# First four tiles of a two-layer expert kernel: loaded, split and summed by chunks of the contraction, with the expert's number read from DRAM into a register

**Trace summary.** The page is one execution under the profiler, slowest core; times in us unless marked ns, Lnnn a source line. Parts: engine busy times, 40 slices in busy tenths (PEclk is TensorE's granted clock), DMA queues, the critical chain, the costliest instruction groups (busy, mean ns, idle before and its releaser), DMA issues.

```text
span 714.1 us, 9318 instructions
## 1 busy us (share of the span) xinstructions
PE 702.1 (98%) x3086; PEld 578.1 (81%) x3086; DVE 436.0 (61%) x588; ACT 327.3 (46%) x434; POOL 114.2 (16%) x150
## 2 busy tenths in 40 slices
PE   7999999999999999999999999999999999999996
PEld 4888888888888888888888888888888888887884
DVE  4434474556855568446784557755586555868657
ACT  5644454444534454443544444444445444543441
POOL 0130010002300032000410004100041000415102
PEclk9999999999999999999999999999999999999999
DMA  7534235353253532624335352543425433263301
GB/s 266 198 115 147 89 118 206 104 165 127 90 206 119 175 103 89 233 104 162 103 134 190 103 182 83 173 158 131 155 92 204 143 124 131 99 236 104 103 16 59
DMA packets 28752, 98.83 MB, mean 138 GB/s; under 512 B 3522, under 2 KB 3650, under 8 KB 27714
## 3 DMA queue, kind: packets, MB, share of 16 engines
q1 hardware_dynamic: 26210, 90.79, 37.0%
q0 software_dynamic: 2240, 7.34, 2.7%
q10 hardware_dynamic: 288, 0.52, 0.2%
HBM read 90.25 MB, written 8.39 MB: 138 GB/s over the span
## 4 chain that ended last, share of the span: by engine, by line
PE 94%; DVE 2%; ACT 1%; DMA 1%; POOL 1%; issue 1%; DVEq 0%; SPq 0%; POOLq 0%; ACTq 0%
PE h_bank L231 16%; PE h_bank L233 16%; PE h_bank L232 16%; PE row_bank L233 15%; PE row_bank L232 15%; PE row_bank L231 15%; DMA w_raw<-weights_dram 1%; DVE h_low L441 1%; ACT squares L417 0%; DVE result L479 0%; DVE rows L590 0%; POOL var_eps L683 0%; POOL rstd L686 0%; DVEq L456 0%; DVE w_low L435 0%
## 5 line engine op out<-in xcount | busy, mean ns | idle before, releaser
L435 DVE TENSOR_TENSOR w_low<-w_raw,w_high 128x1024 fp32r<-128x1024 f32 x126 | 155.0, 1230 | 156.7 <-ACT w_high L325 156.7
L325 ACT CAST w_high<-w_raw 128x1024 fp32r<-128x1024 f32 x126 | 132.8, 1054 | 157.5 <-PE row_bank L233 156.7
L231 PE MATMUL h_bank<-x_high,w_high 128*128 128x512 f32 x512 | 199.6, 390 | 4.0 <-DVE w_low L567 3.5
L233 PE MATMUL h_bank<-x_high,w_low 128*128 128x512 f32 x512 | 199.2, 389 | 0.0
L232 PE MATMUL h_bank<-x_low,w_high 128*128 128x512 f32 x512 | 199.2, 389 | 0.0
L231 PE MATMUL row_bank<-w_high,h_high 128*128 128x512 f32 x512 | 199.2, 389 | 0.0
L232 PE MATMUL row_bank<-w_low,h_high 128*128 128x512 f32 x512 | 199.2, 389 | 0.0
L233 PE MATMUL row_bank<-w_high,h_low 128*128 128x512 f32 x512 | 199.2, 389 | 0.0
L331 ACT ACTIVATE hidden<-h_bank,bias 128x512 f32<-128x512 f32 x128 | 88.4, 690 | 199.1 <-PE h_bank L233 199.1
L441 DVE TENSOR_TENSOR h_low<-hidden,h_high 128x512 fp32r<-128x512 f32 x128 | 92.8, 725 | 104.6 <-ACT h_high L334 104.4
L231 PEld LDWEIGHTS h_bank<-x_high,w_high 128*128 128x128 f32 x512 | 96.1, 188 | 25.6 <-DVE w_low L567 4.0
(11 more groups left out here) (50 smaller groups left out, 244.0 us busy)
## 6 DMA issues: line engine op xcount, KB each, us to landing
w_raw<-weights_dram SPq DMA_DIRECT2D x126, 512.0 KB, 3.3
x_residual<-x_rows_dram SPq DMA_DIRECT2D x8, 1024.0 KB, 6.0
x_raw<-xT_dram SPq DMA_DIRECT2D x30, 256.0 KB, 4.7
out_dram<-result POOLq DMA_DIRECT2D x28, 256.0 KB, 2.3
param<-params_dram SPq DMA_DIRECT2D x8, 768.0 KB, 7.9
w_raw<-weights_dram SPq DMA_DIRECT2D x4, 256.0 KB, 5.2
out_dram<-result SPq DMA_DIRECT2D x4, 256.0 KB, 2.0
x_raw<-xT_dram ACTq DMA_DIRECT2D x2, 256.0 KB, 3.4
```

What stands on the lines that cost most here:

```text
L231: pe.matmul(bank, s_high, m_high, start=first, stop=False)
L233: return pe.matmul(bank, s_low, m_high, start=False, stop=last)
L325: act.copy(w_high[:, slot if to is None else to, :], w_raw[:, slot, :]) \
L435: dve.tensor_tensor(w_low[:, to, :], w_raw[:, slot, :], as_f32(w_high[:, to, :]), ALU.subtract).then_inc(w_split, 1)
```

**Starting point.**

| what | value |
|---|---|
| time, median of 3 runs (lowest to highest) | 716.06 us (716.0 to 716.21) |
| time of the profiled execution, its span | 716.13 us, 714.1 us |
| TensorE busy | 702.1 us, 98% of the span, 3086 products |
| VectorE, ScalarE busy | 436.0 us (61%), 327.3 us (46%) |
| granted TensorE clock, mean | 0.998 |
| TensorE's chain in the span | 94% of the chain that ended last |
| TensorE's wait for the low part of tile 0 (longest) | 3.5 us |

**Computes.**

```python
h = gelu(einsum('bsh,bhi->bsi', x, Wi[expert]) + bi[expert])      # H = 512, I = 2048, exact gelu
o = einsum('bsi,bih->bsh', h, Wo[expert]) + bo[expert]
r = o + x
y = (r - mean(r)) * rsqrt(var(r) + 1e-12) * gamma[expert] + beta[expert]
# then each group of four columns of y is rotated by the batch's angles theta and phi
out0, out1 = y0 * cos(theta) + y1 * sin(theta), -y0 * sin(theta) + y1 * cos(theta)
out2, out3 = y2 * cos(phi) + y3 * sin(phi), -y2 * sin(phi) + y3 * cos(phi)
```

**Patch.** SyncE reads the first expert's number straight from DRAM into a register. The Wi parts of the first four tiles are loaded by chunks of the contraction, each one transfer for all four tiles with pieces of 512 bytes (chunk 0 is cut into tile 0 and tiles 1 to 3); the two later chunks of x lie between them, and the Wo parts of the four tiles follow. ScalarE and VectorE split chunk by chunk over the four tiles. TensorE sums the chunks 0 and 1 for all four tiles, the products with the rounded weights ahead of those with the rest, then the chunks 2 and 3 tile by tile; all four hidden tiles are summed ahead of the first row products, where before it was three. There are 11 warm-up products in place of 14. The rest of the first batch and the other seven batches are as they were.

```diff
--- before.py
+++ after.py
@@ -15,7 +15,7 @@
 P = 128
 LN_EPS = 1e-12
 RING = 4
-WARM_UPS = 14
+WARM_UPS = 11
 LAG = 2
 SPARES = 2
@@ -98,7 +98,8 @@
         residual_landed = sem("residual_landed")
         param_landed = sem("param_landed")
-        wi_landed = [sem(f"wi_landed{t}") for t in range(LAG)]
+        wi_landed = [sem(f"wi_landed{k}") for k in range(KC)]
+        first_landed = sem("first_landed")
         expert_landed = sem("expert_landed")
         bias_landed = sem("bias_landed")
         angle_landed = sem("angle_landed")
@@ -142,6 +143,9 @@
             return int(isinstance(b, int) and b == BATCHES - 1)
+        out_order = ((0,), (1, 2), (3,), ())
         def is_first(n):
             return isinstance(n, int) and n == 0
@@ -167,6 +171,8 @@
             def load_batch(b, last=False):
+                if is_first(b):
+                    sp.wait_ge(expert_landed, 16)
                 e = expert_of(b)
                 for t in range(TILES - RING):
                     if t == RING + 1:
@@ -193,23 +199,30 @@
                     sp.wait_ge(w_split, TILES * (b + 1) - RING + slot + 1)
                     load_tile(e_next, slot, slot)
+            e_first = sp.value_load(experts[0:1, 0:1], min_val=0, max_val=E - 1)
+            def load_chunk(k, first=0, count=RING, landed=None):
+                cols = slice(k * P, (k + 1) * P)
+                tiles = slice(first, first + count)
+                sp.dma_start(w_raw[:, tiles, cols],
+                             weights[e_first, tiles][:, :, cols].rearrange("t p c -> p t c")) \
+                    .then_inc(wi_landed[k] if landed is None else landed, 16)
+            def load_x(k):
+                sp.dma_start(x_raw[:, k, :], xT[0][:, k, :]).then_inc(x_landed[k], 16)
+            load_chunk(0, 0, 1, first_landed)
+            load_chunk(0, 1, RING - 1)
+            load_chunk(1)
+            load_x(2)
+            load_chunk(2)
+            load_x(3)
+            load_chunk(3)
             sp.dma_start(expert[:], experts).then_inc(expert_landed, 16)
-            sp.wait_ge(expert_landed, 16)
-            e_first = expert_of(0)
-            def load_part(t, part, landed):
-                sp.dma_start(w_raw[:, t, part], weights[e_first, t][:, part]).then_inc(landed, 16)
-            load_part(0, slice(0, WI), wi_landed[0])
-            for k in range(KC // 2, KC):
-                sp.dma_start(x_raw[:, k, :], xT[0][:, k, :]).then_inc(x_landed[k], 16)
             sp.dma_start(bias[:], biases).then_inc(bias_landed, 16)
-            for t in range(1, LAG):
-                load_part(t, slice(0, WI), wi_landed[t])
-            for t in range(LAG):
-                load_part(t, slice(WI, TILE_W), w_landed[t])
-            for slot in range(LAG, RING):
-                load_tile(e_first, slot, slot)
+            for t in range(RING):
+                sp.dma_start(w_raw[:, t, WI:], weights[e_first, t][:, WI:]).then_inc(w_landed[t], 16)
             sp.dma_start(angle[:], angles.to_broadcast([P, BATCHES * 2])).then_inc(angle_landed, 16)
             load_batch(0)
             with sp.Fori(1, BATCHES - 1) as b:
@@ -234,10 +247,7 @@
             def sum_hidden(b, t, slot, w_slot=None):
                 w_slot = slot if w_slot is None else w_slot
-                if is_first(b) and isinstance(t, int) and t < LAG:
-                    pe.wait_ge(wi_split, t + 1)
-                else:
-                    pe.wait_ge(w_split, TILES * b + t + 1)
+                pe.wait_ge(w_split, TILES * b + t + 1)
                 for k in range(KC):
                     if is_first(t):
@@ -248,6 +258,41 @@
                                         (x_high[:, k, :], x_low[:, k, :]), k == 0, k == KC - 1)
                 mm.then_inc(hidden_summed, 1)
+            def first_group():
+                cols = slice(0, P)
+                pe.wait_ge(x_high_ready, 1)
+                pe.wait_ge(wi_high_ready, 1)
+                pe.matmul(h_bank[:, 0, :], w_high[:, 0, cols], x_high[:, 0, :], start=True, stop=False)
+                pe.wait_ge(x_split, 1)
+                pe.matmul(h_bank[:, 0, :], w_high[:, 0, cols], x_low[:, 0, :], start=False, stop=False)
+                pe.wait_ge(wi_split, 1)
+                pe.matmul(h_bank[:, 0, :], w_low[:, 0, cols], x_high[:, 0, :], start=False, stop=False)
+                for k in range(KC // 2):
+                    cols = slice(k * P, (k + 1) * P)
+                    tiles = range(0 if k else 1, RING)
+                    pe.wait_ge(x_split, k + 1)
+                    pe.wait_ge(wi_high_ready, k + 2)
+                    for t in tiles:
+                        for moving in (x_high, x_low):
+                            pe.matmul(h_bank[:, t, :], w_high[:, t, cols], moving[:, k, :],
+                                      start=k == 0 and moving is x_high, stop=False)
+                    pe.wait_ge(wi_split, k + 2)
+                    for t in tiles:
+                        pe.matmul(h_bank[:, t, :], w_low[:, t, cols], x_high[:, k, :], start=False, stop=False)
+                for t in range(RING):
+                    for k in range(KC // 2, KC):
+                        if t == 0:
+                            pe.wait_ge(x_split, k + 1)
+                            pe.wait_ge(wi_split, k + 2)
+                        cols = slice(k * P, (k + 1) * P)
+                        mm = three_products(h_bank[:, t, :], (w_high[:, t, cols], w_low[:, t, cols]),
+                                            (x_high[:, k, :], x_low[:, k, :]), False, k == KC - 1)
+                    mm.then_inc(hidden_summed, 1)
             def add_share(slot, s, first, last):
                 cols = slice(s * P, (s + 1) * P)
@@ -258,7 +303,7 @@
             def add_tile(b, t, slot, first=False):
                 pe.wait_ge(h_split, TILES * b + t + 1)
-                if is_first(b) and isinstance(t, int) and t < LAG:
+                if is_first(b) and isinstance(t, int) and t < RING:
                     pe.wait_ge(w_split, t + 1)
                 for s in range(SB):
@@ -276,10 +321,14 @@
                 mm.then_inc(rows_summed, 1)
             def batch(b, last=False):
-                for t in range(LAG):
-                    sum_hidden(b, t, t)
+                if is_first(b):
+                    first_group()
+                else:
+                    for t in range(LAG):
+                        sum_hidden(b, t, t)
                 for t in range(LAG, RING):
-                    sum_hidden(b, t, t)
+                    if not is_first(b):
+                        sum_hidden(b, t, t)
                     add_tile(b, t - LAG, t - LAG, first=(t == LAG))
                 with pe.Fori(1, GROUPS - 1) as g:
                     for j in range(RING):
@@ -357,7 +406,10 @@
                 e = act.value_load(expert[0:1, bass.ds(b, 1)], min_val=0, max_val=E - 1)
                 for t in range(RING):
-                    if t < LAG:
+                    if is_first(b):
+                        for ahead in out_order[t]:
+                            high_w_out(ahead)
+                    elif t < LAG:
                         high_ahead(b, 0, t)
                     activate(b, e, t, t)
                     if t >= LAG:
@@ -388,10 +440,14 @@
                 act.wait_ge(tile_used, EARLY * b + EARLY)
                 high_w(b + 1, 0, 1)
-            def high_part(t, part, landed, ready):
-                act.wait_ge(landed, 16)
-                act.copy(w_high[:, t, part], w_raw[:, t, part]).then_inc(ready, 1)
+            def high_w_in(k, first=0, count=RING, landed=None):
+                act.wait_ge(wi_landed[k] if landed is None else landed, 16)
+                tiles, cols = slice(first, first + count), slice(k * P, (k + 1) * P)
+                act.copy(w_high[:, tiles, cols], w_raw[:, tiles, cols]).then_inc(wi_high_ready, 1)
+            def high_w_out(t):
+                act.wait_ge(w_landed[t], 16)
+                act.copy(w_high[:, t, WI:], w_raw[:, t, WI:]).then_inc(w_high_ready, 1)
             for k in range(KC // 2):
                 act.dma_start(x_raw[:, k, :], xT[0][:, k, :]).then_inc(x_landed[k], 16)
@@ -399,12 +455,11 @@
             act.wait_ge(constant_ready, 1)
             act.activation(table_loader[:], minus_half[:], ACT.Gelu)
             high_x(0, range(1))
-            high_part(0, slice(0, WI), wi_landed[0], wi_high_ready)
-            high_x(0, range(1, KC))
-            for t in range(1, LAG):
-                high_part(t, slice(0, WI), wi_landed[t], wi_high_ready)
-            for t in range(LAG):
-                high_part(t, slice(WI, TILE_W), w_landed[t], w_high_ready)
+            high_w_in(0, 0, 1, first_landed)
+            high_w_in(0, 1, RING - 1)
+            for k in range(1, KC):
+                high_x(0, range(k, k + 1))
+                high_w_in(k)
             act.wait_ge(expert_landed, 16)
             act.wait_ge(bias_landed, 16)
             batch(0)
@@ -546,8 +601,11 @@
                 for group in range(GROUPS):
```

(29 more changed lines are left out.)

**Outcome.** About level: a run takes 0.37% less time than it did.

The changed kernel took 713.53 us (median of six runs, 713.06 to 714.04), the kernel before 716.03 us (715.71 to 716.88) beside it: a ratio of 0.9963, 95% interval 0.9952 to 0.9974. The forecast was 713.9 us. The span of the profiled execution fell from 714.1 to 711.7 us. The page of the changed kernel, its span and its busy line, has nearly the same busy time on TensorE as before (702.1 us), so what went away is idle time.

The account below looks back on a forecast made before the run. TensorE, busy for 98% of the span, was taken to bound the kernel, with holes only at the start. Ending the 48 hidden products at 18.7 us instead of 20.8 gains 2.1 us, giving 713.9 us, range 711.9 to 716.4.

Parts of the forecast that it names:

- That the gain is the time at which the 48 hidden products of the first four tiles end: Start of kernel: these products end at 18.7 us, against near 20.8 had they stood together before; 2.1 us gained.
- When the first product comes: Start of TensorE's work: register read and a first 64 KB piece bring the first product from 9.44 to about 5.5 us.
- That chunk 3 of the weights sets the pace: First four tiles: 21 products (4.8 us) wait for chunk 3, landing at 12 to 15 us, likeliest 12.5, split by 14.
- That small pieces hold back the supply: Early weight loads: 2048 pieces of 512 bytes at 55 to 80 ns each take 7 to 10 us over 16 engines.
- a slower outcome of 720.6 us: Early loads: small pieces cost 111 ns each, chunk 3 lands near 19 us, products end at 25.3; slower overall 0.15.
- That the warm-ups taken away are worth nothing: Hole before the first product: the removed warm-ups lie in it and are worth nothing.
- That the Wo parts come in time: After the first four tiles' Wi loads: Wo parts follow at the higher rate, split before the row products want them.

**Why the prediction was right.**

**The main cause.** The kernel gained 2.5 us (713.53 us for 716.03) because the first four tiles are now summed in the order in which their bytes land. For each 512 KB of x and weights that land TensorE has 12 products to make, about 2.7 us, so it can start at 5.86 us instead of 9.44 and wait little afterwards. The fifth tile, the first behind the four (tile 4 from here on), then begins at 23.82 us instead of 26.21, and those 2.39 us are the 2.4 us by which the span shrank. With the same early start and the same loads of Wo behind those of Wi, but the four tiles loaded and summed tile by tile, the kernel took 715.74 us, no better than before: tile 0 then waits 1.36 and 0.62 us for the rest of x. With the early start alone in the kernel before it took 719.09 us. What the early start adds to the order is less clear: with chunk 0 of the weights in one piece of 256 KB the first product came at 7.53 us and the median was 714.97 us, 1.4 us more, though in the execution that was traced tile 4 began only 0.11 us later.

**That the gain is the time at which the 48 hidden products of the first four tiles end.** Right. The prediction put that end at 18.7 us (its terms, 14 and 4.8, add up to 18.8), against 20.8 had the kernel before made these products together. The first row product began at 18.39 us, and tile 4 began 2.39 us earlier where 2.1 were forecast.

**When the first product comes.** It was put at about 5.5 us and came at 5.86, 3.58 us earlier than before. Most of that (2.3) is the first piece of 64 KB in place of 256 KB: it was there for the cast 2.7 us after its issue, the large one 5.0 us. The rest is the earlier issue (0.3), the shorter cast (0.30 us for 0.62) and that the first product waits for no low part (0.6). The read into a register brings the issue of the first weights forward by 0.27 us (2.74 us, against 3.01 with the number through SBUF), but that this reaches TensorE is not shown: with the number through SBUF the first product came at 5.72 us and the kernel took 713.95 us, which the noise does not tell from 713.53.

**That chunk 3 of the weights sets the pace.** Right for the changed kernel: issued at 6.12 us, it landed 5.9 us later, was cast at 12.01 and ready at 13.51 (forecast: landed at 12.5, split by 14), with TensorE waiting 0.51 us for its low part and the products behind it without a hole. The delays ahead of it vanish in that wait: with the three products of a tile in turn, 0.3 to 0.5 us later at the start, the kernel took 713.53 us again. The forecast landing was near partly by luck, as two terms of it were off to opposite sides: 2.1 MB at 229 GB/s gave 11.2 us, 0.8 too early, and the cost of small packets then moved it to 12.5, 0.5 too late.

**That small pieces hold back the supply.** Wrong. The prediction estimated 55 to 80 ns for a packet of 512 bytes and put up a slower outcome of 720.6 us on packets that cost as much each as large ones. The larger queue's packets took 52 ns on average in the first 20 us, and with the same bytes in 2 KB pieces chunk 3 was ready at 13.50 us and the kernel took 713.38. The Trainium skill, page "DMA: Bandwidth & Descriptors", section Specifications, names 512 bytes as the smallest transfer for line rate; that wider pieces bring nothing agrees with it. The supply was still below the rate of later stretches: 120 GB/s from 7 to 8 us where 399 came from 12 to 13, and 100 where 406 came with the 2 KB pieces; why is open.

**What the prediction left out.** It did not think of the clock. Three of the kernels have their TensorE at a granted clock of 0.50, 1.2 GHz, for 3.4 us after holes in the traced execution: tile by tile (holes of 1.36 and 0.62 us, then 0.50 from 11.5 to 14.9 us), the early start alone (holes of 1.41, 0.51 and 1.98 us, then 0.50 from 17.2 to 20.6), and the number through SBUF (a hole of 1.42 us, then 0.50 from 15 to 18.4 in the execution that took 715.92 us). Each fall costs about 1.7 us, two thirds of what the change brings. The changed kernel's own trace stays at 1.00 through these products, and so its gain was had in full. This, and not the cost of a packet, was the strongest way to the slower side. The products at 0.50 stand 0.43 us apart, those at 1.00 0.227. The Trainium skill, page "TensorE: Matmul & The Clock Gate", section "Wait — 56ns, not 53.3ns?", has 426.7 and 215.7 ns for 512 columns; the trace agrees for the lower level and is 11 ns above for the higher.

**That the warm-ups taken away are worth nothing.** Not tested by itself; the eleven ended before the first real product, the granted clock was 1.00 behind them, and the first real products already stand 0.23 us apart.

**That the Wo parts come in time.** Right: no wait of TensorE stands between 13.51 us and the start of tile 4.

**What to carry to other kernels.**

At the start of a kernel, order the products by what lands first and count how many each landed byte allows; a first product that comes early is worth only what the supply behind it can keep fed. Take the gain from the end of the first group, not from its start, and ask of each new hole whether the clock will fall behind it: here one fall cost 1.7 us, about as much as the hole ahead of it (1.4 to 2 us). A piece small enough to land early is cheap: 512-byte pieces cost nothing that the traces show.

**What was not expected.**

The granted clock fell behind holes of 1.4 to 2 us in the middle of the first products, and did not fall in the kernel before behind a hole of 3.53 us right after the warm-ups, nor in the kernel with chunk 0 in one piece behind 1.47 us there, nor in the kernel with the early start alone behind its first hole, of 1.41 us, among real products. So the length of a hole alone does not tell. The fall differs between executions of one kernel, too: with the number through SBUF the times ran from 713.18 us at a mean granted clock of 0.997 to 715.92 at 0.996, where the trace has the fall, and with the early start alone from 717.42 at 0.997 to 719.35 at 0.995.

An early start without the order that feeds it made the kernel 3 us slower than leaving it alone (719.09 us): the first product was 3.2 us earlier, tile 2 was ready 1.8 us later, and the clock took the rest, 1.7 us. In the execution with the highest mean clock it was still 1.4 us slower.
